# Two layers of attention and gated feed-forward: k's rotated term and the scaled rows kept in PSUM, the last 42 value and gate channels in one block, new engine lists

## What was changed

Four things change. The last 42 value channels and the last 42 gate channels of w1 lie in one block of 128 columns, the values from column 0 and the gates from column 64, so the sixth hidden group is one set of 6 matmuls; its gates are read from partitions 64 to 105. The first layout of w1 was two ranges of 682 columns with a pad; it now arrives by four transfers, and its halves are made in two instructions each. The first rotated term of k is written back over the projection in its PSUM bank, and the sum reads it there; TensorE may fill that bank again after the sum. The scaled rows are written back over the turned rows in their bank, which is free after the low half is made; the tile z is gone. A copy of statistics into an unread tile becomes a reciprocal. All five lists of the layers are replaced.

```diff
-    w1 = weights("w1", [P, KD, 2 * HID + P - HID_LAST])
+    w1 = weights("w1", [P, KD, 2 * WHOLE + P])
...
-        return [[w[:, :, 0:2 * HID]] for w in kept.w1]
+        return [[w[:, :, 0:2 * WHOLE + HID_LAST], w[:, :, 2 * WHOLE + HALF:2 * WHOLE + HALF + HID_LAST]] for w in kept.w1]
...
+        for c in range(2):
+            engine.dma_start(landing[:, :, c * WHOLE:(c + 1) * WHOLE],
+                             source[:, :, c * HID:c * HID + WHOLE]).then_inc(kept.weights_in["w1"].sem, 16)
+            engine.dma_start(landing[:, :, 2 * WHOLE + c * HALF:2 * WHOLE + c * HALF + HID_LAST],
+                             source[:, :, c * HID + WHOLE:(c + 1) * HID]).then_inc(kept.weights_in["w1"].sem, 16)
...
+    PE_ORDER = [("scores", 3, 2), ("scores", 3, 3), ("hidden", 1, 4), ("hidden", 1, 5), ("down", 1, 0), ("turn_y", 4, 0),
+                ("turn_probs", 3, 0), ("down", 1, 1), ("turn_probs", 3, 1), ("turn_probs", 3, 2), ("down", 1, 2),
+                ("turn_probs", 3, 3), ("project", 4, 0), ("project", 4, 1), ("down", 1, 3), ("project", 4, 2),
+                ("down", 1, 4), ("turn_probs", 3, 4), ("turn_h", 2, 0), ("project", 4, 3), ("down", 1, 5), ("project", 4, 4),
+                ("values", 3, 0), ("values", 3, 1), ("turn_probs", 3, 5), ("turn_probs", 3, 6), ("project", 4, 5),
+                ("hidden", 2, 0), ("hidden", 2, 1), ("turn_probs", 3, 7), ("hidden", 2, 2), ("values", 3, 2),
+                ("values", 3, 3), ("turn_qk", 4, 0), ("turn_qk", 4, 1), ("turn_qk", 4, 2), ("turn_qk", 4, 3),
+                ("hidden", 2, 3), ("scores", 4, 0), ("output", 3, 0), ("output", 3, 1), ("scores", 4, 1)]
...
-            "project": lambda j, g: (v_ready.of(j, g // 3) if g % 3 == 2 else terms_ready.of(j, 2 * (g // 3) + g % 3)),
+            "project": lambda j, g: (k_sum.of(j, g // 3), terms_ready.of(j, 2 * (g // 3) + 1), v_ready.of(j, g // 3))[g % 3],
...
-            "output": lambda j, g: y1_ready.of(j, 0), "turn_h": lambda j, g: z_ready.of(j, 0),
+            "output": lambda j, g: y1_ready.of(j, 0), "turn_h": lambda j, g: z_lo.of(j, 0),
...
+        def scaled(j):
+
+            return bank("turn_h", j, 0)[:, :].rearrange("p (d t) -> p d t", d=KD)
...
-                    for a in range(2):
+                    for a in range(2 if g < J - 1 else 1):
                         for e, (w, x) in enumerate(products):
                             for d in range(KD):
-                                c = a * HID + g * P
+                                c = a * WHOLE + g * P if g < J - 1 else 2 * WHOLE
...
-                    act.activation(zT[0][:, b], z[:, :, :], ACT.Copy).then_inc(z_hi.sem, 1)
+                    act.activation(zT[0][:, b], scaled(j), ACT.Copy).then_inc(z_hi.sem, 1)
...
-                    first = rot[:, 4 * b + g].rearrange("p (h d) -> p h d", d=HD)
+                    first = rot[:, 4 * b + g].rearrange("p (h d) -> p h d", d=HD) if c == 1 else src
...
-                    dve.tensor_tensor(first, src, table[:, l, c, 0, t].unsqueeze(1).to_broadcast([P, H, HD]), ALU.mult)
...
+                                      ALU.mult).then_inc(swapped.sem, 1)
+                    if c == 0:
+                        dve.wait_ge(*swapped.of(j, g))
+                    dve.tensor_tensor(first, src, table[:, l, c, 0, t].unsqueeze(1).to_broadcast([P, H, HD]),
                                       ALU.mult).then_inc(terms_ready.sem, 1)
...
-                    dve.tensor_tensor(rot[:, m], rot[:, m], rot[:, 8], ALU.add).then_inc(k_sum.sem, 1)
+                    dve.tensor_tensor(rot[:, m], bank("project", j, 3 * g)[:, :], rot[:, 8], ALU.add).then_inc(k_sum.sem, 1)
...
-                    dve.tensor_copy(carrier[:, :], stats[:, b, :, 0])
+                    dve.reciprocal(carrier[:, :], stats[:, b, :, 0])
...
-                        last = dve.tensor_scalar(z[:, d], bank("turn_h", j, 0)[:, d * N:(d + 1) * N],
+                        last = dve.tensor_scalar(scaled(j)[:, d], scaled(j)[:, d],
...
-                    dve.tensor_tensor(zT[1][:, b], z[:, :, :], zT[0][:, b].bitcast(F32), ALU.subtract).then_inc(z_lo.sem, 1)
+                    dve.tensor_tensor(zT[1][:, b], scaled(j), zT[0][:, b].bitcast(F32), ALU.subtract).then_inc(z_lo.sem, 1)
```

More of the change, by code:

```diff
@@ L49 @@
 HID_LAST = HID - (J - 1) * P
+WHOLE = (J - 1) * P
+HALF = P // 2
+LAST = slice(HALF, HALF + HID_LAST)
 VW = 32
@@ L145, in kept_tiles @@
     wo = weights("wo", [P, HP, D])
-    w1 = weights("w1", [P, KD, 2 * HID + P - HID_LAST])
+    w1 = weights("w1", [P, KD, 2 * WHOLE + P])
     w2 = weights("w2", [P, J, D])
     y_in = [Count(sem(f"y_in{b}"), [(j,) for j in range(JOBS) if j % 2 == b], 16) for b in range(2)]
-    weights_in = {piece: Count(sem("in_" + piece), [(l,) for l in range(LAYERS)], 32 if piece == "w2" else 16) for piece in PIECES}
+    weights_in = {piece: Count(sem("in_" + piece), [(l,) for l in range(LAYERS)], {"w1": 64, "w2": 32}.get(piece, 16)) for piece in PIECES}
     high, low = [{piece: Count(sem(name + piece), [(l,) for l in range(LAYERS)]) for piece in PIECES} for name in ("high_", "low_")]
@@ L171, in fetch @@
         sources = [io["wqkv"][l].rearrange("(k p) n -> p k n", p=P)[:, :, c * INNER:(c + 1) * INNER]]
-    elif piece in ("wo", "w1"):
+    elif piece == "wo":
         sources = [io[piece][l].rearrange("(k p) n -> p k n", p=P)]
+    elif piece == "w1":
+        source, landing = io["w1"][l].rearrange("(k p) n -> p k n", p=P), kept.w1[2]
+        for c in range(2):
[3 more added lines that the diff above has]
+                             source[:, :, c * HID + WHOLE:(c + 1) * HID]).then_inc(kept.weights_in["w1"].sem, 16)
+        return
     else:
@@ L213, in load_vectors @@
                          allow_slow_non_contiguous=True).then_inc(done, 16)
-            sp.dma_start(kept.b1[0:HID_LAST, l, c, J - 1:J], src[m:HID].rearrange("(p j) -> p j", j=1),
+            sp.dma_start(kept.b1[LAST, l, c, J - 1:J], src[m:HID].rearrange("(p j) -> p j", j=1),
                          allow_slow_non_contiguous=True).then_inc(done, 16)
@@ L676, in _ @@
                 pool.memset(kept.w2[i][:, J - 1].bitcast(F32), 0.0).then_inc(padded, 1)
-                pool.memset(kept.w1[i][:, :, 2 * HID:].bitcast(F32), 0.0).then_inc(padded, 1)
+                pool.memset(kept.w1[i][:, :, 2 * WHOLE + HID_LAST:].bitcast(F32), 0.0).then_inc(padded, 1)
             def root(s, i):
@@ L826, in layers @@
 def layers(nc, io, dram, out, kept):
[L835 to L867, removed]
@@ L868, in layers @@
-    SP_ORDER = [("shift", 0, 0), ("store_y", -1, 0), ("fetch_w2", -1, 0), ("store_out", -2, 0), ("fetch_wo", 1, 0),
-                ("load_x1", -1, 0), ("load_y", 3, 0)]
+    PE_ORDER = [("scores", 3, 2), ("scores", 3, 3), ("hidden", 1, 4), ("hidden", 1, 5), ("down", 1, 0), ("turn_y", 4, 0),
[6 more added lines that the diff above has]
+                ("hidden", 2, 3), ("scores", 4, 0), ("output", 3, 0), ("output", 3, 1), ("scores", 4, 1)]
@@ new lines, in layers @@
+    ACT_ORDER = [("square", 0, 1), ("copy_turned", -1, 1), ("copy_turned", -1, 2), ("copy_turned", -1, 3),
+                 ("new_high", -3, 4), ("copy_v", 0, 0), ("square", 0, 2), ("exp", -1, 7), ("square", 0, 3),
+                 ("high_z", -2, 0), ("copy_turned", -1, 4), ("copy_turned", -1, 5), ("copy_turned", -1, 6),
+                 ("high_o", -1, 0), ("copy_v", 0, 1), ("fetch_qkv", 0, 0), ("gelu", -2, 0), ("copy_turned", -1, 7),
+                 ("gelu", -2, 1), ("high_u", -2, 0), ("gelu", -2, 2), ("high_u", -2, 1), ("high_o", -1, 1),
+                 ("high_qk", 0, 0), ("high_qk", 0, 1), ("high_qk", 0, 2), ("new_high", -3, 5), ("high_qk", 0, 3),
+                 ("new_high", 0, 0), ("gelu", -2, 3), ("high_u", -2, 2), ("gelu_table", -1, 0), ("exp_table", -1, 0),
+                 ("new_high", 0, 1), ("exp", 0, 0), ("high_u", -2, 3), ("exp", 0, 1), ("exp", 0, 2), ("exp", 0, 3),
+                 ("exp", 0, 4), ("gelu", -2, 4), ("gelu", -2, 5), ("fetch_w1", -2, 0), ("high_y", 1, 0), ("high_u", -2, 4),
+                 ("new_high", 0, 2), ("new_high", -1, 3), ("exp", 0, 5), ("square", 1, 0), ("copy_turned", 0, 0),
+                 ("high_u", -2, 5), ("exp", 0, 6)]
@@ new lines, in layers @@
+    DVE_ORDER = [("low_qk", -1, 1), ("low_o", -2, 1), ("low_qk", -1, 2), ("low_qk", -1, 3), ("max", -1, 0), ("max", -1, 1),
+                 ("gate_up", -3, 3), ("add_y", -2, 0), ("max", -1, 2), ("invert", -1, 0), ("max", -1, 3), ("invert", -1, 1),
+                 ("max", -1, 4), ("invert", -1, 2), ("max", -1, 5), ("max", -1, 6), ("invert", -1, 3), ("max", -1, 7),
+                 ("gate_up", -3, 4), ("gate_up", -3, 5), ("low_y", 0, 0), ("stats", -2, 0), ("invert", -1, 4),
+                 ("invert", -1, 5), ("sum_squares", 0, 0), ("norm", -2, 0), ("floor", 0, 0), ("rotate", 0, 0),
+                 ("invert", -1, 6), ("sum_squares", 0, 1), ("add_k", 0, 0), ("rotate", 0, 1), ("floor", 0, 1),
```

(31 more changed lines are left out.)

## The program it belongs to

```python
HID = int(DIM * 4 * 2 / 3)            # 682 = 5 * 128 + 42
def _layer(x, wqkv, qs, ksc, wo, lg, lb, w1, b1, w2, b2):
    h = shift_token(x)
    q, k, v = jnp.split(h @ wqkv, 3, axis=-1)
    q = l2norm(q) * qs
    k = l2norm(k) * ksc
    q, k = rotary_xpos(q, k)          # k * cos / scale + rotate_half(k) * sin / scale
    o = local_attention(q, k, v)
    x = x + o @ wo
    h = shift_token(x)
    h = (h - mu) / jnp.sqrt(var + 1e-05) * lg + lb
    h = h @ w1 + b1
    a, g = jnp.split(h, 2, axis=-1)   # value and gate, 682 channels each
    h = a * jax.nn.gelu(g, approximate=False)
    return x + h @ w2 + b2
```

## Baseline

| | |
|---|---|
| median of 3 runs | 827.42 us (827.36 to 829.26) |
| profiled execution: its own time, its span | 826.51 us, 824.7 us |
| TensorE matmuls busy | 768.1 us (93% of the span), 7120 instructions |
| VectorE, ScalarE, GpSimd busy | 626.0, 572.6, 538.3 us |
| mean granted clock of TensorE | 0.981 |

### Profiler output for the unedited kernel

One profiled execution on the slowest core, in us unless ns is written; L12 is line 12 of the kernel. 1 busy time (PEld: TensorE's weight loads), 2 busy tenths in 40 slices (PEclk: granted clock), 3 DMA queues, 4 the chain that ended last, 5 costly groups with the idle time before them and its releaser, 6 DMA issues.

```text
span 824.7 us, 19698 instructions
## 1 busy us (share of the span) xinstructions
PE 768.1 (93%) x7120; PEld 669.2 (81%) x7120; DVE 626.0 (76%) x1735; ACT 572.6 (69%) x1401; POOL 538.3 (65%) x698
## 2 busy tenths in 40 slices
PE   4999999983798999999999999997999999999987
PEld 4777887762566889898998978896989889898877
DVE  5888888871687887878788787879787878868732
ACT  4467777763376777786877868795968777686934
POOL 4235555654575776767667786868786776868634
PEclk9899999998799999999999999999999999999999
DMA  4043352211000001000000302020201010010111
GB/s 142 13 100 103 91 154 102 61 48 39 0 1 27 1 26 41 14 28 14 27 14 27 116 1 66 14 96 15 72 1 52 2 52 27 27 54 1 40 39 39
DMA packets 44881, 36.81 MB, mean 45 GB/s; under 512 B 10301, under 2 KB 42737, under 8 KB 44785
## 3 DMA queue, kind: packets, MB, share of 16 engines
q1 hardware_dynamic: 42880, 31.80, 13.1%
q10 hardware_dynamic: 1904, 3.76, 1.3%
HBM read 22.96 MB, written 8.39 MB: 38 GB/s over the span
## 4 chain that ended last, share of the span: by engine, by line
PE 60%; DVE 5%; ACT 3%; POOL 3%; issue 2%; DMA 1%; SPq 1%; POOLq 0%; DVEq 0%; ACTq 0%
PE l_ps L1165 15%; PE l_ps L1089 14%; PE l_ps L1176 7%; PE l_ps L1148 6%; PE l_ps L1136 5%; PE l_ps L1114 5%; PE l_ps L1123 4%; PE l_ps L1101 4%; PE l_ps L1070 1%; ACT l_probs L1226 1%; DVE l_probs L1361 1%; POOL r_w1lo L192 1%; DMA r_yn<-y 1%; DVE l_ssq L1323 1%; DVE l_rot L1331 1%
## 5 line engine op out<-in xcount | busy, mean ns | idle before, releaser
L1286 POOL TENSOR_TENSOR l_probs<-l_probs,l_share 128x128 f32<-128x128 f32 (+1 forms) x256 | 124.5, 517 | 82.5 <-DVE l_share L1366 82.5
L1226 ACT ACTIVATE l_probs<-l_probs,l_nm 128x128 f32<-128x128 f32 (+1 forms) x256 | 113.5, 445 | 23.2 <-DVE l_nm L1361 22.9
L1271 POOL TENSOR_TENSOR l_rnorm<-l_ssq,l_mhalf 128x8 f32<-128x8 f32 x64 | 104.4, 1638 | 37.3 <-DVE l_ssq L1341 37.0
L1361 DVE CUSTOM_DVE_ANT_0 l_probs<-l_ps,r_mask,l_rnorm 128x128 f32<-128x128 f32 (+1 forms) x256 | 92.8, 409 | 6.1 <-PE l_ps L1114 4.0
L1301 POOL TENSOR_TENSOR l_ulo<-l_uf,l_uhi 128x256 fp32r<-128x256 f32 x96 | 71.3, 744 | 26.0 <-ACT l_uhi L1252 25.8
L803 DVE TENSOR_REDUCE x_nm<-x_ps 128x2 f32<-128x512 f32 x128 | 79.9, 683 | 10.8 <-PE x_ps L538 9.3
L1165 PE MATMUL l_ps<-l_zThi,r_w1hi 128*128 128x256 f32 x384 | 84.0, 300 | 4.4 <-issue 4.3
L1232 ACT ACTIVATE l_probsT<-l_ps 128x384 f32<-128x384 f32 x128 | 58.3, 485 | 41.3 <-PE l_ps L1123 41.3
L1165 PE MATMUL l_ps<-l_zTlo,r_w1hi 128*128 128x256 f32 x384 | 77.1, 283 | 0.0
L1165 PE MATMUL l_ps<-l_zThi,r_w1lo 128*128 128x256 f32 x384 | 76.9, 281 | 0.0
L654 ACT ACTIVATE x_probs<-x_ps 128x512 f32<-128x512 f32 x128 | 66.1, 607 | 6.8 <-PE x_ps L565 5.7
(11 more groups left out here) (163 smaller groups left out, 2399.0 us busy)
## 6 DMA issues: line engine op xcount, KB each, us to landing
r_yn<-y SPq DMA_DIRECT2D x16, 256.0 KB, 2.7
x_xin<-in_x SPq DMA_DIRECT2D x8, 256.0 KB, 2.8
x_cin<-in_ctx SPq DMA_DIRECT2D x8, 256.0 KB, 3.1
x_xres<-in_x SPq DMA_DIRECT2D x8, 256.0 KB, 4.6
x<-x_x SPq DMA_DIRECT2D x8, 256.0 KB, 5.5
y<-x_y SPq DMA_DIRECT2D x8, 256.0 KB, 2.1
l_h<-l_y SPq DMA_DIRECT2D x16, 128.0 KB, 2.7
y<-l_h SPq DMA_DIRECT2D x8, 256.0 KB, 2.1
```

Source lines behind the costliest of these rows:

```text
L1226: last = act.activation(probs[:, g, at], probs[:, g, at], ACT.Exp, scale=-1.0, bias=nm[:, b, g, t:t + 1], accum_out=total[:, b, g, t:t + 1])
L1271: pool.tensor_tensor(rnorm[:, b, t, c], ssq[:, b, t, c], mhalf[:, :], ALU.pow).then_inc(norm_ready.sem, 1)
L1286: last = pool.tensor_tensor(p, p, share[:, b, g, t:t + 1].to_broadcast([P, (t + 1) * P]), ALU.mult)
L1361: last = dve.tensor_tensor_reduce(probs[:, g, at], bank("scores", j, g)[:, at], mask[:, at], rnorm[:, b, t, 1, g:g + 1], BIGGEST, ALU.add, ...
```

## A guess before measuring

TensorE was taken to set the pace in both layers. From 827.4 us, 11.4 us for fewer matmuls and 1.5 us for shorter waits at start and end were subtracted, giving about 814.5 us, range 806 to 821.

## On the chip

Faster: a run takes 1.4% less time than it did.

| | before | after |
|---|---|---|
| median | 827.39 us (824.69 to 829.26, 4 runs) | 815.39 us (813.84 to 816.12, 4 runs) |
| ratio to before | | 0.9855, 95% interval 0.9823 to 0.9887 |
| profiled execution, span | 824.7 us | 812.0 us |
| TensorE matmuls busy, instructions | 768.1 us, 7120 | 756.8 us, 7024 |

The time fell by 12.0 us to 815.39 us, close to the forecast of 814.5 us. The parts of the sum came out differently.

A forecast was written before the change was run, and what follows sets the result against it.

The forecast's parts named there:

- TensorE sets the pace and 6 matmuls fewer save 0.71 us a job: Sixth hidden group: TensorE is the busiest engine in both layers, and 6 matmuls in place of 12 save 0.71 us per job.
- All 16 jobs give that saving, 11.4 us: Sixth hidden group of every job: 16 x 0.71 = 11.4 us, all on the path as long as TensorE has work.
- VectorE's shorter operations are off the path, 1 to 2 us at start and end: zTlo's subtraction and k's sum: about 1.9 us less per job off the path; 1 to 2 us in all at start and end.
- The new lists move some us either way: Lists of the layers: because they are new, other waits can move by some us either way.
- The longer hold of k's bank is covered by the new order: k's bank, held until its sum: in the new TensorE list its next user comes after work that covers the hold.
- the named danger: k's longer-held bank stalls TensorE 0.96 us in each of 32 halves: 30.9 us lost, about 847 us; chance of slower 0.06.

## Afterwards

### Why the time was right and its parts were not

The main cause of the gain is less work on TensorE, which sets the pace in ordinary jobs, together with shorter waits at the turn from the first layer to the second. The kernel went from 827.39 to 815.39 us. The sixth hidden group of each of the 16 jobs (a job is one sample of one layer) now takes 6 matmuls and not 12 (the merged block). The nine ordinary distances from the output stage of one job to that of the next fell from 36.10 to 35.35 us, 6.8 us in all; the four distances around the turn fell by 10.3 us, of which 5.2 us were less idle time of TensorE; and 4.4 us were lost in the last distance and at the end.

**TensorE sets the pace and 6 matmuls fewer save 0.71 us a job: right in ordinary jobs.** With the merged block alone the distance fell from 36.10 to 35.39 us, which is 0.71 us. With the 6 matmuls run twice in the changed kernel it rose from 35.35 to 35.99 us. Taking the spacing in the chain (12 matmuls in 1.42 us) and not the mean duration of 280 ns, which counts the overlap, gave this size.

**All 16 jobs give that saving, 11.4 us: the mis-sized term.** The merged block alone brought 827 to 828 us down to 822.28 us, a ratio of 0.9921 (0.9902 to 0.994), about 6 us. The step that failed is the clause that all of it lies on the path. At the turn of the layers TensorE waited for the second layer's weights, a reload of y and VectorE, and there the merged block alone saved only 0.2 us in four distances (155.87 to 155.70 us): its idle time grew from 8.5 to 9.5 us, and a second stretch of 3.4 us at a granted clock of 0.50 lay in it. In the last distance and at the end it saved nothing (59.7 us before, 60.3 us with the block), as TensorE stood idle there for 2.8 us more. In all, from the first output stage on, idle time rose by 3.8 us and time at the lower clock cost about 1.2 us more, an estimate; TensorE's own work did shrink by about 11 us. Busy shares of 97 to 99% over 160 to 290 us didn't show this: the turn, from 464.6 to 620.4 us, is spread over both windows.

**VectorE's shorter operations are off the path, 1 to 2 us at start and end: wrong place.** The durations were foreseen well (zTlo's subtraction 1976 to 681 ns, k's sum 964 to 679 ns), though with the new lists alone, and all inputs in SBUF, they already fell to 965 and 727 ns. In ordinary jobs they gave nothing: with both terms back in SBUF the distance stayed at 35.35 us. The mean of 1976 ns held one subtraction of 7.88 us at the turn, beside a GpSimd conversion of w1 of 6.04 us that began 0.9 us earlier; TensorE's first hidden matmul of the second layer started 0.1 us after that subtraction ended, after a wait of 4.3 us. With the scaled rows in PSUM the longest subtraction took 0.69 us, but that matmul still waited 3.1 us for the conversion itself, so the stretched subtraction was worth about 1.2 us. The kernel with the old lists, the merged block and the scaled rows in PSUM but k's term in SBUF took 817.41 us, and its turn was 3.2 us shorter than with the merged block alone; of that, 0.4 us lie at the wait for the conversion, and the rest at waits for VectorE's product of value and gate (1.8 us, gone) and for y (1.7 to 0.6 us). So VectorE's shorter operations may count at the turn, but this is not shown apart from the rest. The Trainium skill, page "SBUF — State Buffer", section "Who interferes with whom", says that a VectorE instruction with two SBUF inputs contends with a GpSimd instruction that reads SBUF, and that one with at most one SBUF input, outside the two-port modes, doesn't; the traces agree for GpSimd's larger operations, with 1882 ns in the median with two inputs in SBUF and 680 ns with one in PSUM. They don't for its power of 128x8, which reads SBUF too: with the new lists alone, 13 of 16 subtractions with two inputs in SBUF ran wholly beside it and took 673 to 680 ns. The longest there, 4.99 us, again ran beside the conversion of w1.

**The new lists move some us either way: under-sized.** The lists alone took 821.91 us, a ratio of 0.9924 (0.9902 to 0.9947). They shortened the turn by 6.6 us (TensorE's idle time there fell from 8.5 to 3.8 us) and the ordinary distance by 0.24 us, and they lengthened the end by 2.3 us. The forecast had gained a little at the end. There the changed kernel's TensorE stood idle for 4.2 us, then did 4 transposes and 6 matmuls of the previous job where the kernel before had 4 and 12, and stood idle for 1.2 us more. The last hidden stage then began at a granted clock of 0.50, the lower of its two levels (1.2 of 2.4 GHz), and its 66 matmuls took 10.75 us, where 72 had taken 8.75 us at 1.00. This comes with the lists and not with the block: with the new lists alone 72 matmuls took 11.47 us, and with the block alone 66 took 8.09 us.

**The longer hold of k's bank is covered by the new order: right, and the named danger is real.** The forecast's way to be slower was a stall on k's bank, 847 us. With the old lists under the changed kernel this happened: TensorE waited 22.7 us in 16 waits for k's sum, the distance was 37.26 us and the time 843.83 us. With k's term back in SBUF, and the same lists, the distance was 35.39 us and the time 817.41 us. That the stall came so near 847 us is in part luck: the forecast had 32 waits of 0.96 us, and there were 16 of 1.4 us on average.

So the total came out near 814.5 us partly by luck: the block alone gave about 5 us less than its term, and the shorter waits at the turn, which were not counted, gave that back, less what the end took. The shares aren't additive. The block alone gained about 6 us and the lists alone 5.5 us, and with the 6 matmuls run twice the changed kernel still gained 7 us. The lists alone are enough for most of the idle time that left the turn (4.7 of 5.2 us); what PSUM adds to them is open, since the kernel with the lists and the block but the terms in SBUF (819.25 us) can't be told from the changed one (815.39 us) by the intervals of their ratios, 0.9847 to 0.9909 and 0.9823 to 0.9887. The kernel with the old lists, the block and the scaled rows in PSUM (0.9852 to 0.9892) can't either, so it isn't shown that moving k's term and remaking the lists brought anything beyond it.

### What to carry to other kernels

Price a saving on the pacing engine by its spacing in the chain, and count it only for the periods in which that engine doesn't wait: list the distances from job to job first, and treat the turn between phases and the end as cases of their own. Before two phases are compared, look where the granted clock fell in each: here a stretch of 3.4 us at 0.50 lay in the turn of one kernel and in the last distance of the other. Before a buffer is held longer, find in the order of the work the next user of that buffer; the same hold cost nothing with one order and 1.9 us a job with another. Where a mean is far above its neighbours, look at the largest duration and at what ran beside it.

### What the hardware showed that was not expected

A VectorE subtraction of 128x512 with both inputs in SBUF took 7.88 us beside a GpSimd operation of 6.04 us and three shorter ones right behind it, and 0.68 us with one input in PSUM. With the new lists alone and both inputs still in SBUF it took 0.67 to 0.68 us in the 13 jobs in which only GpSimd's power of 128x8 ran beside it: what GpSimd does at that moment decides, and not only where the inputs lie. Writing a product back over its own PSUM bank took 699 ns, against 678 ns into SBUF, so for VectorE PSUM was a good scratch place; its price is the time for which the bank is held.
